# Front end, weight buffers and table fetches of a fused attention and FFN kernel on 8 cores

### What does this kernel compute?

```
# L0_cond: W = W_sess[session]; h = gelu(x^T W + b_sess[session]); a = (h W2 + b2) * time mask
# L0_attn: 32 heads of 16, rope, causal softmax over 32 tokens, plus a gated softmax over 10 prefix rows
# L0_cond2: one of 8 tables of 512x512 (1 MB), chosen for each sequence
# L0_ffn:  quantise the input, multiply by int weights, add bias, round
x = x + L0_attn(L0_cond(x, ...), w_attn, w_proj, adapter_wte, gating)
x = x + L0_ffn(L0_cond2(x, weight, adapter_ids), w_ffn, bias, weight_scale, ...)
```

### Which lines change?

- The raw w_proj and w_ffn get buffers of their own, which are the addresses of their low parts, so that each low part is written over its raw weight. Tables 3 and 4 are fetched once the v weights have landed, before GpSimd's first split, and no longer after attention of tile 0 and the split of w_ffn. The fetch of tables 12 and 13 moves ahead of GpSimd's work of its round and waits for the q and k product of tile 3.
- On the load queue w_qkv chunk 1 comes ahead of x tile 1, and the v weights ahead of x tile 3.
- On TensorE the order becomes hidden(0), 5 products on zeros, condition(0), 3 products on zeros, turn_a(0), hidden(1), q and k of tile 0 with condition(1) ahead of its last chunk, turn_a(1). ScalarE and VectorE follow that order.
- keep_v of tile 0 is shared between ScalarE and VectorE. turn_q of tiles 0 to 2 writes the v bank and comes behind turn(t+1), with no wait for the kept prefix weights.

```diff
...
-        wp = [sb("wp_hi", [P, KC, CH], F32R), sb("wp_lo", [P, KC, CH], F32R)]
-        wf = [sb("wf_hi", [P, KC, CH], F32R), sb("wf_lo", [P, KC, CH], F32R)]
+        wp_high, wf_high = sb("wp_hi", [P, KC, CH], F32R), sb("wf_hi", [P, KC, CH], F32R)
+        with ExitStack() as early:
+            se = lambda name, shape, dt=F32: early.enter_context(nc.sbuf_tensor("s_" + name, shape, dt))
+            wp_raw, wf_raw = se("wp_raw", [P, KC * CH]), se("wf_raw", [P, KC * CH], I32)
+        wp, wf = [wp_high, sb("wp_lo", [P, KC, CH], F32R)], [wf_high, sb("wf_lo", [P, KC, CH], F32R)]
...
         wq_raw = raw[:, 0:3 * KC * CH].rearrange("p (c o) -> p c o", c=KC)
-        wp_raw = raw[:, 3 * KC * CH:4 * KC * CH]
-        wf_raw = raw[:, 4 * KC * CH:5 * KC * CH].bitcast(I32)
...
-        PROJ, XT, Y2, QT, Z = (B_MIX, B_Q), (B_Z, B_K), (B_Z, B_V), (B_MIX, B_S), (B_Z, B_S + 1)
+        PROJ, XT, Y2, Z = (B_MIX, B_Q), (B_Z, B_K), (B_Z, B_V), (B_Z, B_S + 1)
+
+        QT = lambda t: (B_MIX, B_S) if t == TILES - 1 else (B_V,)
...
             load_wq(0)
+            load_wq(1)
             load_x(1)
-            for c in range(1, KC):
-                load_wq(c)
+            load_wq(2)
+            load_wq(3)
             load_x(2)
+            sp.dma_start(wq_raw[:, :, 2 * CH:], wq_src[:, :, 2 * CH:]).then_inc(wv_in, 16)
             load_x(3)
-            sp.dma_start(wq_raw[:, :, 2 * CH:], wq_src[:, :, 2 * CH:]).then_inc(wv_in, 16)
             sp.dma_start(gate[:, :], gating.rearrange("(a b) -> a b", a=1).to_broadcast([P, 1])).then_inc(gate_in, 16)
             sp.wait_ge(x_in[TILES - 1], 16)
-            sp.dma_start(wp_raw.rearrange("p (c o) -> p c o", c=KC), w_proj.rearrange("(c p) o -> p c o", p=P)).then_inc(wp_in, 16)
-            sp.dma_start(wf_raw.rearrange("p (c o) -> p c o", c=KC), w_ffn.rearrange("(c p) o -> p c o", p=P)).then_inc(wf_in, 16)
+            sp.dma_start(wp_raw[:, :].rearrange("p (c o) -> p c o", c=KC), w_proj.rearrange("(c p) o -> p c o", p=P)).then_inc(wp_in, 16)
+            sp.dma_start(wf_raw[:, :].rearrange("p (c o) -> p c o", c=KC), w_ffn.rearrange("(c p) o -> p c o", p=P)).then_inc(wf_in, 16)
             for dst, src in ((sc[:, 0:1], in_scale), (sc[:, 1:2], out_scale), (ws[:, :], w_scale), (bi[:, :].bitcast(I32), bias)):
...
                         pe.wait_ge(S["hi_w"], c + 1)
+                        if c == KC - 1:
+                            condition(1)
                     product_in(t, 0, c, t == 0)
...
             def values(t):
-                last(pe, "v_kept", t)
                 if t == 0:
                     done(pe, "a_out", 2)
+                if t >= 2:
+                    done(pe, "q_low", t - 2)
                 for c in range(KC):
...
             def turn_q(t):
-                if t + 1 < TILES:
-                    done(pe, "pat_kept", t + 1)
-                else:
+                if t == TILES - 1:
                     whole(pe, "x1_done", t)
...
                     for c in chunks(t, k):
-                        m = pe.transpose(ps[:, QT[k], chunk(c)], o[t % 2][:, chunk(c)], ident)
+                        m = pe.transpose(ps[:, QT(t)[k], chunk(c)], o[t % 2][:, chunk(c)], ident)
                     m.then_inc(S["q_turned"], 1)
...
                               stop=True).then_inc(S["hbias_done"], 1)
+            def fill(n):
+                for _ in range(n):
+                    pe.matmul(ps[:, B_V, :], warm[:, 0:P], warm[:, :], start=True, stop=True)
+
             hidden(0)
+            pe.wait_ge(S["hbias_ready"], 2)
+            fill(FILL[0])
+            condition(0)
+            fill(FILL[1])
+            turn_a(0)
             hidden(1)
-            condition(0)
-            turn_a(0)
             queries_keys(0)
+            turn_a(1)
             hidden(2)
-            condition(1)
             for c in range(KC):
...
             turn(0)
-            turn_a(1)
             turn_prefix()
...
                 last(act, "att_done", t, GROUPS)
-                for b in range(BPT):
+                for b in range(BPT // 2 if t == 0 else BPT):
                     r = rows_of(b)
...
             wq_high(0)
+            at_high(0)
             wq_high(1)
-            at_high(0)
             wq_high(2)
+            activate(1)
             wq_high(3)
-            activate(1)
+            at_high(1)
             activate(2)
...
             spread_keys(0)
-            at_high(1)
             wv_high(2)
...
             act.wait_ge(wp_in, 16)
-            act.activation(flat_c(wp[0][:, :, :]), wp_raw, ACT.Copy).then_inc(S["wp_high"], 1)
+            act.activation(flat_c(wp[0][:, :, :]), wp_raw[:, :], ACT.Copy).then_inc(S["wp_high"], 1)
             act.wait_ge(S["ones_placed"], 1)
+            keep_v(0)
             prefix_weights(0)
-            keep_v(0)
             at_high(2)
...
+            def keep_v():
+
+                done(dve, "v_done", 0)
+                for b in range(BPT // 2, BPT):
+                    r = rows_of(b)
+                    m = dve.tensor_copy(vbd[r, :, b, 0:HD], ps[r, B_V, :].rearrange("p (h d) -> p h d", d=HD))
+                m.then_inc(S["v_kept"], 1)
+
             def shift_prefix(t):
...
                 pool.tensor_scalar(inside[t], places[:, :], own_len[:, t:t + 1], None, ALU.is_lt).then_inc(S["inside_ready"], 1)
+            pool.wait_ge(S["rows_ready"], 1)
+            pool.wait_ge(wv_in, 16)
+            for n in range(3, SLOTS):
+                fetch_lora(n)
             done(pool, "rope_k", 0)
...
                 wv_low(c)
-            pool.wait_ge(S["rows_ready"], 1)
             pool.wait_ge(S["lo_w"], KC)
...
             normalise_prefix(0)
-            done(pool, "att_done", 0, GROUPS)
-            pool.wait_ge(S["wp_low"], KC)
-            fetch_lora(3)
             for t in range(1, TILES):
                 more = t + 1 < TILES
+                if t + 2 == TILES:
+                    done(pool, "qk_done", TILES - 1)
+                    for n in range(BATCH - LATE, BATCH - LATE // 2):
+                        fetch_lora(n)
                 normalise_prefix(t)
...
                     rope(t + 1)
-                if t + 2 == TILES:
-                    for n in range(BATCH - LATE, BATCH - LATE // 2):
-                        fetch_lora(n)
                 if more:
...
                     done(pool, "pat_done", t)
-                    if t == 1:
-                        pool.wait_ge(S["wf_low"], KC)
-                        fetch_lora(4)
                     for n in range(SLOTS + BPT * (t - 1), min(SLOTS + BPT * t, BATCH - LATE)):
```

More of the change, by code:

```diff
@@ L34 @@
 MASKED = -1.0e30
-WARM = 9
+WARM, FILL = 9, (5, 3)
 _layout, _at = {}, 0
@@ L284, in condition @@
                     pe.wait_ge(S["zeroed"], 1)
+                    pe.wait_ge(S["w_placed"], 3)
                 done(pe, "gelu_done", t, 2)
@@ L420, in attend @@
             def attend(t):
-                done(pe, "v_kept", t)
+                pe.wait_ge(S["v_kept"], t + 2)
                 done(pe, "sub_done", t, GROUPS)
@@ L565, in _ @@
                 turn_prefix_weights(t)
-                turn_q(t - 1)
                 if more:
                     turn(t + 1)
+                turn_q(t - 1)
                 turn_values(t)
@@ L655, in q_high @@
                     so_far(act, "q_turned", t, k)
-                    act.activation(flat_c(qh[:, :, :])[:, columns(t, k)], ps[:, QT[k], columns(t, k)], ACT.Copy, bias=-MAGIC).then_inc(S["q_high"], 1)
+                    act.activation(flat_c(qh[:, :, :])[:, columns(t, k)], ps[:, QT(t)[k], columns(t, k)], ACT.Copy, bias=-MAGIC).then_inc(S["q_high"], 1)
             def round_z(t):
@@ L694, in _ @@
             act.wait_ge(wf_in, 16)
-            act.activation(flat_c(wf[0][:, :, :]), wf_raw, ACT.Copy).then_inc(S["wf_high"], 1)
+            act.activation(flat_c(wf[0][:, :, :]), wf_raw[:, :], ACT.Copy).then_inc(S["wf_high"], 1)
             for t in range(1, TILES):
@@ L897, in q_low @@
                     so_far(dve, "q_high", t, k)
-                    dve.scalar_tensor_tensor(flat_c(ql[:, :, :])[:, columns(t, k)], ps[:, QT[k], columns(t, k)], -MAGIC,
+                    dve.scalar_tensor_tensor(flat_c(ql[:, :, :])[:, columns(t, k)], ps[:, QT(t)[k], columns(t, k)], -MAGIC,
                                              flat_c(qh[:, :, :])[:, columns(t, k)].bitcast(F32), ALU.add, ALU.subtract).then_inc(S["q_low"], 1)
@@ L927, in _ @@
             wq_low(3)
+            a_out(1)
             rope(0)
-            a_out(1)
+            at_low(1)
             keep_prefix_keys()
             spread_keys(0)
-            at_low(1)
             prefix()
@@ L939, in _ @@
             shift_prefix(0)
+            keep_v()
+            prefix_sums(0)
             a_out(3)
-            prefix_sums(0)
             at_low(2)
```

### What did one profiled run look like?

One profiled execution on the slowest core, in us unless ns is written; L12 is line 12 of the kernel. 1 busy time (PEld: TensorE's weight loads), 2 busy tenths in 40 slices (PEclk: granted clock), 3 DMA queues, 4 the chain that ended last, 5 costly groups with the idle time before them and its releaser, 6 DMA issues.

```text
span 141.5 us, 2924 instructions; the slowest of 8 cores (135.4 to 141.5 us)
## 1 busy us (share of the span) xinstructions
PE 123.9 (88%) x1219; PEld 87.2 (62%) x1219; DVE 84.3 (60%) x161; ACT 56.2 (40%) x91; POOL 46.8 (33%) x44
## 2 busy tenths in 40 slices
PE   6948699998999769999979999968999949799980
PEld 2711577354886657886468688724987715686470
DVE  3651870978957571869985378815414963434373
ACT  0361740669813966321556042061721380403110
POOL 7493000076698710013208800281853010012000
PEclk9996558999999999999999999999999999999999
DMA  1879999850099662000001999947999997000102
GB/s 33 235 201 254 319 269 295 276 160 0 5 239 398 257 218 83 5 0 0 0 0 35 364 294 252 415 206 232 324 317 327 283 364 310 7 0 16 60 5 74
DMA packets 8093, 25.22 MB, mean 178 GB/s; under 512 B 2440, under 2 KB 2832, under 8 KB 6032
## 3 DMA queue, kind: packets, MB, share of 16 engines
q0 software_dynamic: 2304, 16.78, 35.3%
q1 hardware_dynamic: 4736, 8.19, 18.8%
q10 hardware_dynamic: 1040, 0.06, 0.5%
HBM read 23.98 MB, written 1.05 MB: 177 GB/s over the span
## 4 chain that ended last, share of the span: by engine, by line
PE 48%; DMA 26%; DVE 8%; ACT 7%; issue 4%; POOL 3%; SPq 2%; POOLq 0%; ACTq 0%
DMA s_lora<-in_w_lora,s_lora_rows 20%; PE ps L318 16%; PE ps L481 10%; DMA s_x<-in_x 5%; PE ps L457 4%; POOL s_lora L1001 3%; PE ps L507 3%; PE ps L428 2%; PE ps L293 2%; PE ps L277 2%; ACT s_vbd L612 1%; PE ps L438 1%; PE ps L352 1%; PE ps L417 1%; DVE s_kbd L817 1%
## 5 line engine op out<-in xcount | busy, mean ns | idle before, releaser
L1001 POOL DMA_INDIRECT s_lora<-in_w_lora,s_lora_rows x12 | 11.8, 983 | 13.5 <-DVE s_wf_lo L801 6.1
L318 PE MATMUL ps<-s_wqk_hi,s_ath 128*128 128x512 f32 x32 | 14.2, 443 | 1.1 <-ACT s_ath L605 0.7
L481 PE MATMUL ps<-s_lora,s_work 128*32 128x512 f32 x96 | 10.9, 595 | 3.3 <-DMA s_lora<-in_w_lora,s_lora_rows 3.3
L612 ACT ACTIVATE s_vbd<-ps 32x512 f32<-32x512 f32 x16 | 9.7, 606 | 9.8 <-PE ps L318 9.6
L318 PE MATMUL ps<-s_wqk_lo,s_ath 128*128 128x512 f32 x32 | 13.5, 422 | 0.0
L318 PE MATMUL ps<-s_wqk_hi,s_atl 128*128 128x512 f32 x32 | 13.5, 422 | 0.0
L985 POOL TENSOR_TENSOR s_pa<-s_pa,s_sma 128x320 f32<-128x320 f32 x4 | 2.9, 737 | 28.3 <-DVE s_sma L856 28.3
L993 POOL TENSOR_TENSOR s_wv_lo<-s_lora,s_wv_hi 128x512 fp32r<-128x512 f32 x4 | 5.0, 1278 | 18.6 <-DVE s_kbd L823 16.9
L817 DVE TENSOR_TENSOR s_kbd<-ps,s_cst 128x512 f32<-128x512 f32 x8 | 5.2, 686 | 7.1 <-PE ps L318 7.1
L481 PEld LDWEIGHTS ps<-s_lora,s_work 128*32 128x32 f32 x96 | 3.2, 109 | 9.5 <-issue 9.5
L318 PEld LDWEIGHTS ps<-s_wqk_hi,s_ath 128*128 128x128 f32 x32 | 6.7, 209 | 3.6 <-issue 1.2
(11 more groups left out here) (150 smaller groups left out, 294.1 us busy)
## 6 DMA issues: line engine op xcount, KB each, us to landing
s_lora<-in_w_qkv SPq DMA_DIRECT2D x4, 512.0 KB, 10.4
s_x<-in_x SPq DMA_DIRECT2D x4, 256.0 KB, 9.8
s_lora<-in_w_qkv SPq DMA_DIRECT2D x1, 1024.0 KB, 14.0
s_lora<-in_w_proj SPq DMA_DIRECT2D x1, 1024.0 KB, 7.2
s_lora<-in_w_ffn SPq DMA_DIRECT2D x1, 1024.0 KB, 10.1
out_rows<-s_o_even SPq DMA_DIRECT2D x2, 256.0 KB, 5.9
s_ws<-in_w_scale SPq DMA_DIRECT2D x1, 256.0 KB, 9.8
s_bi<-in_bias SPq DMA_DIRECT2D x1, 256.0 KB, 10.1
```

What stands on the lines that cost most here:

```text
L318: m = pe.matmul(ps[:, third, :], (ath, atl)[a][:, t, c, :], w, start=(c == 0 and n == 0), stop=(c == KC - 1 and n == 2))
L481: m = pe.matmul(ps[rows_of(b), Y2[k], to], work[:, c * P + TOK * b:c * P + TOK * (b + 1)], table(BPT * t + b)[:, c * CH + to.start:c * CH ...
L612: m = act.activation(vbd[r, :, b, 0:HD], ps[r, B_V, :].rearrange("p (h d) -> p h d", d=HD), ACT.Copy)
L1001: pool.indirect_dma_start(table(n), None, lora_src, bass.IndirectOffsetOnAxis(ap=lora_rows[:, n:n + 1].bitcast(U32), axis=0)).then_inc(arr ...
```

### How fast was the old version?

| what | value |
|---|---|
| time, median of 3 runs | 145.96 us (143.43 to 149.35) |
| the profiled execution's own time | 143.49 us |
| its span on the slowest core (7) | 141.5 us |
| the other cores | 135.4 us (core 6, mean TensorE clock 1.000) to 141.0 us (core 0, 0.974); core 7 has 0.964 |
| busy share PE, DVE, ACT, POOL | 88%, 60%, 40%, 33% |
| chain that ended last, by engine | PE 48%, DMA 26%, DVE 8%, ACT 7% |
| granted clock from 11.0 to 16.4 us | 0.59 |
| gelu of tile 0, both halves | 8.55 to 9.81 us |
| second product of tile 0 (L293) | 1.88 us, and 1.08 us for tile 1 |

### Faster or slower?

The kernel now needs 3.4% less time.

| | before | after |
|---|---|---|
| time, median | 144.82 us (4 runs, 143.43 to 149.35) | 138.63 us (4 runs, 138.08 to 139.10) |
| ratio after to before | | 0.9655, 95% interval 0.9587 to 0.9724 |
| profiled execution, its own time | 143.49 us | 139.10 us |
| spans of the eight cores | 135.4 to 141.5 us | 131.3 to 136.9 us |

The kernel became faster by 3.45%. The forecast gain, 8.7 us from the 143.5 us it set out from, is 6.1%, that is 1.8 times the measured one (from the median before it would be 6.9%, twice the measured one). The cores did not draw together: their spans lay 6.1 us apart and now lie 5.6 us apart.

What follows compares the result with a forecast made beforehand. The prediction took TensorE, busy 88% of the span, to set the pace where the change acts. Front end and keep_v 5 us, tables 2.5 and turn_q 1.5 summed to 9 us, from 143.5 to 134.5; it predicted 134.8 us, range 130.5 to 140.0.

Steps and rivals of the forecast that it cites:

- draw together: Spans of the eight cores: the slowest core's lost clock mostly parts it from core 6 at 135.4, so they should converge.
- the table fetches: Steady part, TensorE's 3.3 us of waits for tables: earlier fetches of the tables return about 2.5 to 3.3 us.
- the front end: Tile 0's q and k product: starts near 13.7 us instead of 16.4, ends near 21 instead of 24.87; 4 us.
- The start: Tile 0's q and k product: starts near 13.7 us, after x tile 1 lands near 12.6, instead of at 16.4.
- The length: Tile 0's q and k product: ends near 21 us, set by the fourth chunk's split ending near 19.5, with condition(1) contained.
- The clock part: Early TensorE, granted clock 0.59 then 0.80: at full clock the q and k product's 24 matmuls need about 5.5 us.
- The shared copy of v: Before attention of tile 0: halving keep_v(0) removes TensorE's 1.0 us wait.
- turn_q: Steady rounds: its 2.2 us of waits go behind turn(t+1), which returns 1.5 us.
- the way in which it might not: Shared table transfers run no faster, cores wait at adapt(2), early tables delay weights: 143.5 us; no separate chance given.

### Why was the prediction wrong on the size and right on the direction?

**The main cause of the gain is the table fetches: tables 3 and 4 are asked for at about 20 us and no longer behind attention of tile 0 and the split of w_ffn.** The forecast gave them 2.5 to 3.3 us of 9, by the waits for tables of the slowest core before (3.3 us). With the fetches alone put back the kernel took 143.72 us against 138.63 us after and 144.29 us before, and the mean end of the eight cores moved back by 3.85 of the 4.49 us that the change had brought. The step was right in kind: three tables instead of four now stand before adapt(1), and TensorE waits there for no table on any core. What was missed is that the price of late tables is not the wait seen before. A TensorE that arrives earlier at the same transfers waits longer (4.5 us in the slowest core with the fetches put back; 3.8 us in the mean of the cores, 2.4 before and 1.1 after), and behind those waits its clock fell, so adapt(1) took 5.10 us on that core and not 3.57. The 3.85 us is what the fetches are worth on top of the other parts. What they would bring alone, in the kernel before, no run shows.

**The step that failed is the front end, priced at 4 us.** The forecast had the q and k product of tile 0 start near 13.7 us instead of 16.4 and end near 21 instead of 24.87, by the slowest core. In the mean of the cores it starts at 15.54 us instead of 15.75 and ends at 22.82 instead of 23.07, and rope ends 0.24 us earlier. So 3.6 us of the forecast at the product's end are missing, half by the start and half by the core that was compared.

1. The start was 1.8 us too early. The mask was put right behind the second product. It waits for b2, four tiny loads that land as late as 13.5 us, which costs 0.4 to 2.8 us on five cores, 0.9 us in the mean of all eight. In the kernel before, x of tile 1 was waited for about as long and hid most of it. Without the b2 loads the product starts at 14.06 us, 1.5 us earlier. The other 0.6 us of this is a late clock: on two of the eight cores of the kernel after TensorE's first products ran at half speed up to about 13.7 us, the gelu of tile 0 ended at 12.6 and 12.8 us instead of 9.5 to 10.3, and the product started at 17.1 and 17.3 us. No core of the kernel before had that. It also occurs with the old front end (one core of eight), so it is not shown to come of the change.
2. The start and the end were compared in the core that was slowest before. It had a long wait and a low clock. Its product ended at 24.87 us, and that of the mean at 23.07, which is the other 1.8 us; core 6 had started the product at 14.65 us and took 6.05 for it, before the change.
3. The length came out as forecast, 7.28 us against 7.3, but by luck. It was read from the split of the last weight chunk, with condition(1), the second product of tile 1, in its shadow. There is no such shadow: TensorE works through, and condition(1) takes 1.0 us within the product. With condition(1) and turn_a(1) put back where they were the product takes 6.47 us, and the stretch from rope to attention is 0.6 us longer on undisturbed cores, since part of the same work then stands there; the time is the same (138.60 us). The order of TensorE's work was exchanged; its amount was not made less.

The clock part was right in its direction: the granted clock of 11.0 to 16.4 us is 0.81 after (0.59 before), and of 16.4 to 31.0 us 0.95 (0.80), each on the slowest core. The Trainium skill, TensorE: Matmul & The Clock Gate, Part 1, says that the gate halves TensorE's clock according to how busy the engine has been; the trace agrees: in the kernel before a product of 512 columns is shown with 0.63 us at the lower level (1.2 GHz) and 0.39 at the upper (2.4 GHz). With the whole front end put back the kernel took 140.67 us, with an interval that overlaps that of the kernel after; attention of tile 0 started 1.0 us later and the last instruction of a core ended 0.3 us later. So it was worth 0.3 to 1.0 us in the means of all cores, up to 1.5 us at attention where the cores with the late clock are left out, and not 4.

**The shared copy of v was right in kind and oversized at the end.** The copies of tile 0's v into the attention operand (keep_v), shared between two engines, were to give 1.0 us. Between the kernel before and the one with only the front end put back, which ahead of attention differ in this and in the early fetch of tables 3 and 4, the stretch from rope to attention is 1.0 us shorter on most cores (17.83 instead of 18.86), and attention of tile 0 starts 0.74 us earlier in the mean, but projection only 0.34 us: between them TensorE waits 0.3 us for GpSimd's division of the prefix weights, which stands behind two splits of w_proj, 2.48 us together. The slowest core's chain in the kernel after runs through it.

**turn_q gave more than was forecast where no table was late, and less at the end.** turn_q, the transposes of the quantised tile ahead of its FFN product, was to give 1.5 us in all. With turn_q alone put back the three rounds are 0.97, 0.96 and 0.33 us longer on cores that wait for no table, which is the whole 2.2 us of waits seen before. In the means, the stretch from adapt(0) to adapt(1) is 0.92 us longer, and the next one, which ends in a wait for tables on six cores of the kernel after, is 0.28 us shorter. What remains at the end lies between 0.1 and 0.9 us.

**The terms were added as if none stood in the way of another.** A start 5 us earlier was to reach the end whole, and the forecast had named the way in which it might not: cores that start earlier only to wait at adapt(2). Six of eight cores of the kernel after wait there 0.5 to 2.6 us for tables 9 to 11. These can be asked for only when tile 1's tables have been used, and on the slowest core they are asked for at 95.68 us, 2.3 us after adapt(1) has ended, since in GpSimd's program they also stand behind the turned prefix weights of tile 2. Asking for them without that wait was not tried. Holding back the two tables fetched behind them did not remove the wait: the three took 13.8 us in the mean of the cores, as before that edit (13.9), and 15.8 us on the worst core. The Trainium skill, DMA: Bandwidth & Descriptors, Anatomy of one DMA, gives 2.0 us and 436 bytes per ns for a transfer, which makes an estimate of 4.4 us for 1 MB; the trace does not reach that, as a table takes 11.7 us in the median from issue to landing (slowest core after), with others under way beside it. Whether what slows them is the eight cores' common demand on memory, or tables 12 and 13, which are asked for some 8 us ahead of them, was not tried.

### What carries over to other kernels?

Before pricing a wait that is to go, list everything else that the same consumer waits for: small loads issued last can land as late as the large one that hides them. A faster stretch ahead of a transfer whose issue and rate are fixed pays only up to that transfer; moving the transfer earlier into idle time of the DMA queues then makes the other gains count. Price a change in all cores' stages, as the slowest core of one execution has bad luck that another will have next time. Before comparing means, look for cores whose first products took twice as long as on the others: two such cores in eight moved the mean start here by 0.6 us.

### What did the runs show of the hardware that was not expected?

- Four loads of 0.1 KB each, issued at 3.0 to 4.8 us beside the weights, took 6.0 to 8.7 us to land, as long as a 256 KB tile of x (7.63 us).
- A wait of 2.9 us for tables on one core was followed by a granted clock of 0.69 from 110.0 to 113.7 us, and adapt(2) took 5.34 us instead of 3.64 (core 0 of the kernel with condition(1) moved back). A wait of 2.0 us was followed by the same on core 1 of the kernel without b2, and one of 2.6 us on core 0 of the kernel after was not.
- The same three table transfers took 13.9 us in the mean of the cores (11.6 to 15.3) in the kernel after, with two more behind them, and 13.8 us (12.6 to 15.8) with none behind them.
- On two of eight cores of the kernel after, TensorE worked from 1.2 us on with few gaps and yet ran its products at half speed up to about 13.7 us; on the other six they were at full speed from 4 to 6 us on.
